# Softmax attention: the value product of a step in two halves of 256 query columns

## The diff under test

The product of a step is issued in two calls, for query columns 0 to 255 and 256 to 511 of each head. The first stays behind head 1's scores; the second goes behind head 3's scores, ahead of the fill. In the first step of a group, which carries the last product of the group before (step 32 of an image too), both stay behind head 1's scores. The signal that the product is done comes with the second half.

```diff
-            def products(n, s, parity):
+            def products(n, s, parity, part):
 
                 g, tt = s // TILES, s % TILES
-                pe.wait_ge(exp_done, GROUP * (STEPS * n + s) + GROUP)
-                if tt == 0:
-                    positive(pe, o_free, 4 * n + g)
+                w = HALF // 2
+                if part == 0:
+                    pe.wait_ge(exp_done, GROUP * (STEPS * n + s) + GROUP)
+                    if tt == 0:
+                        positive(pe, o_free, 4 * n + g)
                 for j in range(GROUP):
                     last = nc.tensor.matmul(
-                        ps_o[32 * j:32 * j + 32, :], vs[:, parity, tt, g // 2, :],
-                        probs[:, s % PROBS, j * HALF:(j + 1) * HALF],
-                        start=(tt == 0), stop=(tt == TILES - 1), skip_group_check=True)
-                last.then_inc(pv_done, 1)
+                        ps_o[32 * j:32 * j + 32, part * w:part * w + w], vs[:, parity, tt, g // 2, :],
+                        probs[:, s % PROBS, j * HALF + part * w:j * HALF + part * w + w],
+                        start=(tt == 0 and part == 0), stop=(tt == TILES - 1), skip_group_check=True)
+                if part == 1:
+                    last.then_inc(pv_done, 1)
...
                         if j == 1 and steps and s:
-                            products(n, s - 1, parity)
+                            products(n, s - 1, parity, 0)
+                        if j == (1 if s % TILES == 0 else 3) and steps and s:
+                            products(n, s - 1, parity, 1)
```

## The program it belongs to

```python
q = (x @ Wq).reshape(b, s, N_HEADS, D_K)            # 16 images, 1024 tokens, 8 heads of 16
kk = (x @ Wk).reshape(b, s, N_KV, D_K)              # 2 key heads, 4 query heads on each
v = (x @ Wv).reshape(b, s, N_KV, D_K)
scores = jnp.einsum('bqkgd,btkd->bkgqt', q, kk) * inv_sqrt_dk
attn = jax.nn.softmax(scores, axis=-1)
out = jnp.einsum('bkgqt,btkd->bqkgd', attn, v)
```

## The kernel as it stood

| | before |
|---|---|
| median of three runs | 4121.6 us |
| profiled execution | 4117.05 us, span 4115.3 us |
| TensorE matmul busy | 3277.1 us (80%) |
| VectorE busy | 2906.7 us (71%) |
| ScalarE busy | 2079.2 us (51%) |
| value products | first at 280.3 us, last at 2065.6 us |
| 1100 to 1200 us: TensorE, VectorE, ScalarE busy | 95.31, 85.43, 70.21 us |
| 1100 to 1200 us: granted TensorE clock | 1.00 |

### Profiler output for the unedited kernel

The page is one execution under the profiler, slowest core; times in us unless marked ns, Lnnn a source line. Parts: engine busy times, 40 slices in busy tenths (PEclk is TensorE's granted clock), DMA queues, the critical chain, the costliest instruction groups (busy, mean ns, idle before and its releaser), DMA issues. The chain is left out here.

```text
span 4115.3 us, 68417 instructions
## 1 busy us (share of the span) xinstructions
PE 3277.1 (80%) x20141; PEld 1625.6 (40%) x20141; DVE 2906.7 (71%) x6216; ACT 2079.2 (51%) x3674; POOL 1692.0 (41%) x2076
## 2 busy tenths in 40 slices
PE   2579999999999999999829995288877778558883
PEld 0212233333333323333218884155555555335552
DVE  7578888878788888888527664767767667456664
ACT  3327766767676666667717773012221222146672
POOL 2111233223332323332245554246656665437772
PEclk9769999999999999999959997699999999779995
DMA  2021122211122101212022332001111111033336
GB/s 85 23 47 25 23 40 40 39 39 41 42 41 41 33 23 34 40 39 40 12 82 95 103 104 63 12 25 39 39 36 38 39 38 34 28 117 99 103 97 260
DMA packets 124150, 226.26 MB, mean 55 GB/s; under 512 B 36304, under 2 KB 44744, under 8 KB 123672
## 3 DMA queue, kind: packets, MB, share of 16 engines
q1 hardware_dynamic: 84568, 142.33, 13.7%
q0 software_dynamic: 33664, 69.27, 5.4%
q10 hardware_dynamic: 5536, 9.99, 0.7%
HBM read 116.99 MB, written 104.50 MB: 54 GB/s over the span
## 5 line engine op out<-in xcount | busy, mean ns | idle before, releaser
L1228 ACT ACTIVATE b_probs<-b_ps_s 128x512 f32<-128x512 f32 x2048 | 1181.5, 596 | 615.0 <-PE b_ps_s L1281 577.4
L1015 DVE TENSOR_REDUCE b_maxes<-b_ps_m 128x1 f32<-128x1024 f32 x1024 | 1220.4, 1217 | 265.7 <-PE b_ps_m L1269 254.9
L1281 PE MATMUL b_ps_s<-b_qs,b_ks 99*128 99x512 bf16 x2048 | 784.7, 387 | 41.2 <-ACT b_probs L1228 13.6
L1269 PE MATMUL b_ps_m<-b_ks,b_qs 96*128 96x512 bf16 x2048 | 634.1, 392 | 51.8 <-DVE b_maxes L1015 32.0
L1293 PE MATMUL b_ps_o<-b_probs,b_vs 128*32 128x512 f32 x4096 | 545.5, 604 | 34.4 <-ACT b_probs L1228 26.5
L1281 PEld LDWEIGHTS b_ps_s<-b_qs,b_ks 99*128 99x128 bf16 x2048 | 197.9, 97 | 829.6 <-ACT b_probs L1228 677.6
L937 POOL DMA_INDIRECT slots_in<-b_xn,b_slot x256 | 249.9, 976 | 386.7 <-ACT b_probs L1228 341.8
L1911 POOL DMA_INDIRECT pair_rows<-e_y_out,e_xin x284 | 291.3, 1026 | 130.7 <-issue 82.6
L2549 POOL DMA_INDIRECT cards_in<-d_cards,d_slot x256 | 252.2, 985 | 182.2 <-DVE d_slot L2827 95.1
L2481 POOL DMA_INDIRECT d_y<-slots_out,d_slot_now x256 | 246.1, 962 | 138.4 <-issue 62.6
L1269 PEld LDWEIGHTS b_ps_m<-b_ks,b_qs 96*128 96x128 bf16 x2048 | 191.4, 99 | 223.1 <-DVE b_maxes L1015 97.6
(11 more groups left out here) (492 smaller groups left out, 6273.9 us busy)
## 6 DMA issues: line engine op xcount, KB each, us to landing
b_qs<-b_q_parts SPq DMA_DIRECT2D x96, 256.0 KB, 7.9
e_xin<-cards_in SPq DMA_DIRECT2D x71, 260.0 KB, 2.8
c_xin<-slots_in SPq DMA_DIRECT2D x71, 256.0 KB, 2.6
slots_out<-c_y_out SPq DMA_DIRECT2D x71, 256.0 KB, 2.0
f_pairs<-pair_rows SPq DMA_DIRECT2D x32, 512.0 KB, 8.2
b_q_parts<-b_qparts SPq DMA_DIRECT2D x16, 768.0 KB, 3.5
a_x<-in_x_dram SPq DMA_DIRECT2D x8, 1024.0 KB, 10.4
out_dram<-f_turned ACTq DMA_DIRECT2D x16, 512.0 KB, 6.6
```

The lines of the kernel that those rows point to most:

```text
L1015: nc.vector.tensor_reduce(maxes[:, kv, u:u + 1], ps_m[:, u % 2], AX.X, ALU.max).then_inc(m_free, 1)
L1228: nc.scalar.activation(probs[:, s % PROBS, j * HALF:(j + 1) * HALF], ps_s[:, j % 2], ACT.Exp).then_inc(exp_done, 1)
L1269: last = nc.tensor.matmul(ps_m[:, u % 2, half * HALF:(half + 1) * HALF], qs[0:STACK, buffer, h * PX + qt * P:h * PX + qt * P + P], ks[0:ST ...
L1281: nc.tensor.matmul(ps_s[:, j % 2], ks[0:rows, parity, kv * PX + tt * P:kv * PX + tt * P + P], qs[0:rows, parity, h * PX + half * HALF:h * ...
```

## Expected

TensorE was taken to set the attention stage's pace. Fourteen fill steps x 0.21 us x 16 images gave 47 us, about 43 after absorption, plain steps nearly unchanged: 4165 us predicted, range 4110 to 4205.

## Measured

New time over old: 1.0056, so slower.

The changed kernel takes 4138.6 us (median of five runs, 4136.0 to 4147.3) against 4118.7 us before: a ratio of 1.0056 (95% interval 1.0042 to 1.0071), which is +20 us by the medians and +23 by the ratio. The profiled span is 4134.2 us against 4115.3. The prediction was 4165 us with a range of 4110 to 4205; the direction was right, and the size of the loss was about half of the forecast 43 us.

The account below looks back on a forecast made before the run.

Parts of the forecast that it names:

- The price of a second entry and exit: Value product on TensorE: switching into and out of it costs about 0.21 us per call, and the change pays this twice.
- Plain steps: Attention steps without a fill: the second half fills the 0.20 us wait, giving 3.06 us against 3.05 now.
- Fourteen fill steps: Of an image's 32 steps, 14 with a fill each pay 0.21 us: 47 us over 16 images, about 43 after absorption.
- one fill step of 3.28 us: Attention step from 1002.19 to 1005.47: transposes already take the wait's place, so the 0.21 us comes on top.
- The way to the other side: Second half's loads and switch hide behind head 3's scores: split costs 0.05 us, kernel ends near 4090 us; faster 0.14.

## Review

### Why the prediction was right on the direction and wrong on the size

The main cause: to part the value product means to enter and leave it twice in a step, which costs 0.23 us, and where TensorE has no wait that this can go into, the step becomes longer. That is so above all in six of an image's 32 steps, all with a fill (other matmuls that some steps carry behind head 3's scores): steps 1, 2, 6, 7, 15 and 17, each 0.29 to 0.34 us longer, 30 us in 16 images. With the halves apart in these six alone the kernel took 4154.5 us against 4116.6 before (ratio 1.0085); with the whole change except for these six 4112.3 against 4117.1 (0.9994, not to be told from no change); with the product cut in two calls that stay together 4118.5 against 4116.6 (1.0002). The whole change took 4138.6 against 4118.7.

- **The price of a second entry and exit, estimated at 0.21 us: right.** In a plain step, one without a fill, a half costs 0.66 us and the whole had cost 1.09, so two halves cost 0.23 more. The products use 32 columns of the array for each head, the scores the full width, and the step from scores into a product takes 0.31 us where scores to full-width work takes 0.22. The Trainium skill, page "TensorEngine Tiling (Array Packing)", section Tiling Modes, says that a change of tiling mode drains the engine; the extra 0.09 us ahead of the product agrees with that, though no run here separates a drain from an exposed weight load.
- **Plain steps, forecast at 3.06 us against 3.05: right but for 0.02 us.** They took 3.08 to 3.09. The second half fills the 0.20 us for which TensorE had waited for an exponential. The 0.04 us that are left, in eleven such steps, are about 7 us in 16 images, for which the forecast had no term.
- **Fourteen fill steps, each paying 0.21 us, 47 us in all with about 4 absorbed: this step failed.** That nothing absorbs the price was read from one fill step of 3.28 us; the fourteen took 3.05 to 4.78 us, and in several TensorE waits. Two of the fourteen have no product to part or keep the halves together (steps 0 and 16). Steps 3 and 4 are paced by the single PSUM bank of the fills (4.04 and 4.07 us before and after), step 12 and step 28 wait for VectorE, and steps 5 and 22 pay 0.10 us. Six pay in full, and each of these pays more than forecast, 0.29 to 0.34 us, because the fill itself takes longer behind a half product (in step 6 1.00 us to the next scores, against 0.89 behind scores; in step 15 0.50 against 0.44). In the trace of the kernel with the halves apart in these six alone that is 1.88 us an image, 30 us.
- **Gains were not in the sum.** Three stretches became shorter. Parting the product brings head 2's scores and the maximum unit behind them 0.43 us forward. Where VectorE idled for that unit and TensorE later waited for VectorE, the wait shrank from 0.64 to 0.17 us (product parted in step 25, wait at the start of step 27), and at the image's end the second half ran in a 0.69 us wait for the last exponential. With the halves apart in steps 11, 25 and 31 alone the kernel took 4110.0 us against 4117.1 (0.9972). In steps 12 to 14 the change gained 0.29 us; by the traces that comes from step 9, where VectorE's idle time fell from 0.80 to 0.38 us, but no run parts step 9 alone.
- **The account of the change.** An image: the six +1.88, plain steps and steps 5, 22 about +0.6, step 19 +0.36, gains -0.32 (step 12), -0.47 (step 26) and -0.42 (the image's end); together about +1.6 us. With a lower clock in some images the fourteen images between the first and the last became 26.8 us longer in the profile, the first 1.3 longer and the last 4.6 shorter: 23.5 us for the stage, and +20 to +23 measured for the kernel. Step 19 pays because half of its product now stands behind a moment that VectorE sets: TensorE's wait ahead of it grew from 0.32 to 0.71 us. It pays also without the six parted (+0.37 us), and does not with the six alone parted (-0.02).
- **The range held the result by errors that cancel.** Fewer fill steps pay than forecast, each pays more, plain steps and step 19 pay a little, and the gains take back about 19 us.
- **The way to the other side, a switch hidden behind head 3's scores and an end near 4090 us, did not come.** The half behind head 3's scores costs 0.66 us, as much as the one behind head 1's, so nothing of its switch is hidden.

My first account of the gain was wrong too: I read the wait in steps 12 and 26 and parted the product in those two steps, which gave 4117.1 us against 4116.6. The wait is set by when VectorE gets its work, one or more steps earlier.

### What to carry to other kernels

Count a split's fixed price (here 0.23 us) for each step on its own: it is nearly free where a wait follows that it can fill (plain steps, 0.04 us), free where another loop sets the pace (one PSUM bank handed from fill to fill), and fully paid where the engine has work behind work. Ask also what moves forward: an instruction that feeds a second engine 0.43 us earlier shortened a wait of the first engine two steps later. And ask what moves behind a moment that a second engine sets, as in step 19: it is paid though there is a wait in the step. A change that loses in some steps and gains in others is best cut by step: here the six steps that paid were worth more than the whole loss, and the split gained only where the trace showed idle time that it could use.

### What was not expected of the hardware

- Passes of half the columns are free when they follow each other: sixteen take 1.07 us as eight whole ones did, and a kernel with all products cut so took 4118.5 us against 4116.6.
- The granted clock fell during the attention in places where it had not before. Stretches of the changed kernel around step 17 of one image; the first busy time is TensorE's, and the number behind POOL's busy time is the granted clock:

```profile
1022.00:1025.40 3.40, 3.40 (x33) 2.32 (x30) 1.88 (x4) 1.26 (x3) 0.00 (x0) 1.00 0.01 2
1025.50:1028.80 3.30, 3.30 (x14) 0.79 (x13) 3.08 (x29) 1.28 (x3) 0.00 (x0) 0.50 0.00 0
1029.00:1032.30 3.30, 3.30 (x27) 0.93 (x24) 2.81 (x3) 2.54 (x6) 0.00 (x0) 1.00 0.02 7
```

Between 1021.99 and 1023.80 TensorE had run the gate logits, sixteen matmuls of 8 columns, now directly behind a half product; then the clock was 0.50, that is 1.2 instead of 2.4 GHz, although the engine counts as busy throughout. Before the change no image shows this at that place. With the change five of sixteen do, four of which took 12.6 us instead of 11.9 for steps 17 to 19, so about 3 us in all; with the six steps alone it was 5 us. It goes with the product parted in step 17: the three kernels that part it there show a clock of 0.50 in steps 17 and 18 in five, five and six images, and the other five kernels in none. What about the parting lowers the clock was not isolated.
